# Wide graph layer: one more group of four target blocks summed by gathers instead of dense products

### What does this kernel compute?

```python
def _gcn_conv(x, W, b, src, dst, norm, n_nodes):
    m = x @ W
    msg = m[src] * norm[:, None]
    out = jax.ops.segment_sum(msg, dst, num_segments=n_nodes)
    return out + b
...
h = jax.nn.relu(_gcn_conv(x, W1, b1, src, dst, norm, n))    # l3a, 128 -> 256
h = jax.nn.relu(_gcn_conv(h, W2, b2, src, dst, norm, n))    # l3b, 256 -> 256
return _gcn_conv(h, W3, b3, src, dst, norm, n)              # l3c, 256 -> 128
```

### What was edited?

`LOWS[1]` goes from 24 to 28. In l3b the gather steps go from 17 x 5 + 18 = 103 to 17 x 6 + 18 = 120, and the dense groups from seven to six (blocks 24 to 27 leave). The tables of the steps grow accordingly. To make room, two scratch tiles of an earlier stage move into the space of `x`, and the tile `ones` is released with the tiles of the edge stage.

```diff
-LOWS = (16, 24)
+LOWS = (16, 28)
...
-        ones = sb("ones", [P, P])
...
         src_i = sb("src_i", [P, T], I32, edge_ctx)
+        ones = sb("ones", [P, P], F32, edge_ctx)
...
-                hot2 = sb("hot2", [P, 3, P], F32, c2)
+                hot2 = x_room[:, 0:3 * P].rearrange("p (q c) -> p q c", q=3)
                 edge1 = sb("edge1", [ED + 1, P], F32, c2)
-                row1 = sb("row1", [P, FD], F32, c2)
+                row1 = x_room[:, 3 * P:3 * P + FD]
```

### Where does the old version spend its time?

How to read it: one execution, slowest core, us unless ns; L and a number is a source line. 1 busy time by engine, 2 the same in 40 slices (tenths; PEclk the granted TensorE clock), 3 DMA queues, 4 the chain that set the end, 5 groups by cost and what they waited for, 6 DMA issues and landing times. The chain is left out here.

```text
span 4595.0 us, 82749 instructions
## 1 busy us (share of the span) xinstructions
PE 3792.4 (83%) x30748; PEld 2539.8 (55%) x30767; DVE 3061.2 (67%) x6135; ACT 1471.7 (32%) x3024; POOL 2800.8 (61%) x2361
## 2 busy tenths in 40 slices
PE   2887899899899824268887898699979989997999
PEld 2666788888888724234444444455544555554444
DVE  5899999999999957845555243455536666633665
ACT  0333566666556521100000000133224434412332
POOL 3667788888888700056663677477537657624773
PEclk6678999999989867689998999899999999998999
DMA  5344777777777731099996777699956556546997
GB/s 164 113 125 131 221 231 244 241 247 240 235 233 243 221 115 53 28 294 326 320 309 224 239 239 239 204 320 331 318 170 205 188 180 207 179 153 227 332 322 261
DMA packets 611991, 1019.31 MB, mean 222 GB/s; under 512 B 90372, under 2 KB 417056, under 8 KB 611208
## 3 DMA queue, kind: packets, MB, share of 16 engines
q1 hardware_dynamic: 475788, 773.72, 49.5%
q0 software_dynamic: 90848, 199.74, 14.9%
q10 hardware_dynamic: 44956, 40.55, 2.7%
HBM read 736.98 MB, written 276.75 MB: 221 GB/s over the span
## 5 line engine op out<-in xcount | busy, mean ns | idle before, releaser
L874 POOL DMA_INDIRECT x<-p_table,src_i x832 | 1204.7, 1448 | 391.1 <-issue 237.7
L1393 POOL DMA_INDIRECT rows_b<-x_table,low_src x552 | 579.8, 1050 | 587.2 <-POOLq L141 310.2
L1393 POOL DMA_INDIRECT rows_a<-h_table,low_src x412 | 447.1, 1085 | 238.1 <-issue 120.7
L856 ACT CAST st_cnt<-ps_mat 128x512 bf16<-128x512 f32 (+1 forms) x825 | 441.4, 591 | 442.8 <-PE ps_deg L771 379.1
L1472 PE MATMUL po_l3b<-mat_l3b,rows_b 128*128 128x512 f32 (+1 forms) x1372 | 564.3, 558 | 20.1 <-DMA mat_l3b<-weights_fwd 19.2
L1472 PE MATMUL po_l3a<-mat_l3a,rows_a 128*128 128x512 f32 (+1 forms) x882 | 375.4, 573 | 29.1 <-DMA mat_l3a<-weights_fwd 28.3
L1472 PE MATMUL po_l3c<-mat_l3c,rows_a 128*128 128x512 f32 (+1 forms) x882 | 376.5, 574 | 15.8 <-DMA mat_l3c<-weights_fwd 14.6
L1472 PEld LDWEIGHTS po_l3b<-mat_l3b,rows_b 128*128 128x128 f32 x1372 | 239.1, 193 | 239.0 <-issue 218.0
L786 PE MATMUL ps_mat<-rows_a,hot_s 128*128 128x128 bf16 x4851 | 360.9, 226 | 8.6
L601 DVE TENSOR_TENSOR rows_a<-rows_a,slots 128x1792 bf16<-128x1792 bf16 (+1 forms) x198 | 366.6, 1884 | 1.4
L1472 PE MATMUL po_l<-mat_l,rows_a 128*128 128x512 bf16 (+1 forms) x1323 | 291.7, 376 | 85.2 <-DVE mat_l L1712 84.4
(11 more groups left out here) (407 smaller groups left out, 7340.6 us busy)
## 6 DMA issues: line engine op xcount, KB each, us to landing
weights_fwd<-st_wt SPq DMA_DIRECT2D x396, 256.0 KB
mat_l<-counts_fwd SPq DMA_DIRECT2D x112, 896.0 KB
mat_l3a<-weights_fwd SPq DMA_DIRECT2D x56, 1792.0 KB
mat_l3c<-weights_fwd SPq DMA_DIRECT2D x56, 1792.0 KB
counts_rev<-st_cnt SPq DMA_DIRECT2D x588, 128.0 KB
rev_l<-counts_rev SPq DMA_DIRECT2D x84, 896.0 KB
mat_l3b<-weights_fwd SPq DMA_DIRECT2D x42, 1792.0 KB
counts_fwd<-st_cnt SPq DMA_DIRECT2D x396, 128.0 KB
```

The source lines that it names most:

```text
L856: nc.scalar.copy(st_cnt[:, q, :, j * 2 * P:j * 2 * P + n_col], ps_mat[:, f % 3, :].rearrange("p (d c) -> p d c", d=2)[:, :, 0:n_col]).then ...
L874: pool.indirect_dma_start(ring[:, j % RING, t * FD:(t + 1) * FD], None, p_table, bass.IndirectOffsetOnAxis(src_i[:, j * TH + t:j * TH + t ...
L1393: pool.indirect_dma_start(ring[:, j % RL, t, :], None, table, bass.IndirectOffsetOnAxis(low_src[:, j * TH + t:j * TH + t + 1].bitcast(U32), 0)
```

### How fast was the old version?

| | before |
|---|---|
| median of 3 runs | 4602.9 us (4598.59 to 4617.07) |
| profiled execution, its own time | 4596.79 us |
| profiled execution, span of the core | 4595.0 us |
| mean granted TensorE clock | 0.907 of full speed |
| TensorE (PE) busy over the span | 3792.4 us, 83% |
| VectorE (DVE) busy | 3061.2 us, 67% |
| ScalarE (ACT) busy | 1471.7 us, 32% |
| GpSimd (POOL) busy | 2800.8 us, 61% |

### Faster or slower?

Slower: a run takes 1.6% more time than it did.

| | before | after |
|---|---|---|
| median | 4605.3 us (8 runs) | 4682.0 us (4667.0 to 4688.0, 8 runs) |
| ratio, 95% interval | | 1.0158 (1.0141 to 1.0175) |
| span of the profiled execution | 4595.0 us | 4689.9 us |
| mean granted TensorE clock | 0.907 | 0.892 |
| TensorE busy | 3792.4 us | 3788.5 us |

The two dense spans of l3b are 775.5 and 852.9 us long: the wide layer alone became 77 us longer, which is the whole difference of the medians (76.7 us). From the last addition to the last dense pass it is about 75 us in both kernels.

A forecast was written before the change was run, and what follows sets the result against it. GpSimd's gathers (670 us) become the limit in l3b, closely followed by the ScalarE and VectorE loop (690 to 700 us, partly hidden); the stretch returns to about 687 us, so 4602 us, range 4574 to 4628 us.

The forecast's parts named there:

- TensorE as the limit before, and the size of what it saves: In l3b TensorE limits; 196 dense passes removed save about 91 us, 17 added steps cost 12 us, leaving 608 us.
- The price of the gathers: GpSimd in l3b: 1.38 us a gather, 5.5 us a step, 662 us for 120 steps, 670 us until the last sum.
- The step that failed: In l3b, gathers (670 us) and loop with stops (690 to 700 us) bring the stretch back to about 687 us.
- the loop with its stops: ScalarE scales, VectorE subtracts, ScalarE casts: 4.39 us a step, 10 us more at some 11 finished groups; 690 to 700 us.
- a ring of three steps: Buffer of gathered rows in l3b, said to hide part of the loop where it runs behind the gathers.
- A term that was missing: the clock: Dense passes in l3b were counted at 0.46 us each; the forecast had no term for a changed TensorE clock.
- The moved scratch tiles: The forecast said the change acts in the wide layer l3b only, so it gave these tiles no cost.
- The opposite case of the forecast: Gathers in l3b near 0.95 us, 5.0 us a step, stretch about 645 us, kernel 4561 us; over 0.5% faster: chance 0.25.
- The rival that the uneven places of the steps in a chunk cost the time: From a follow-up, not the forecast: even places in l3b make the changed kernel 25 us or more faster; no chance given.

### Why the forecast of no change was wrong

The forecast was 4602 us with a range up to 4628 us; the kernel took 4682 us.

**The main cause.** The dropped group took 90 us of dense passes from TensorE, but the 17 added steps asked more of the engines that prepare rows than they can give in the shorter stretch, and TensorE waited for them: its wait for split rows went from 10.9 to 86.5 us, the wait before the transposes from 27.7 to 52.4 us, and its clock fell. That it is the supply of rows is shown by halving it. With half of the gathers the changed kernel took 4618 us, with half of the scaling, subtracting and casting 4590 us, with both 4520 us, 162 us less than 4682 us and 90 us less than the kernel before beside it (4610 us). All TensorE products stayed in those kernels, and there the stretch of the steps was 597 us in place of 764 us.

**TensorE as the limit before, and the size of what it saves: right at full clock.** Full dense passes fell from 1034 to 839 in the recorded stretch, at 0.46 us 90 us; the products of 17 added steps cost 15 us (89.3 us for 103 steps before, 0.87 us each, where the forecast had 0.7 us). The forecast said 91 and 12 us, and 608 us for TensorE alone. With gathers and split halved the stretch was 597 us.

**The price of the gathers, 5.5 us a step and 662 us for 120 steps: right.** The 480 gathers took 521.0 us and 145.5 us of issue, 1.39 us each and 667 us in all, where 1.38 us and 662 us were forecast. They were not the limit alone: halving them gave less than halving the scaling and splitting of the rows.

**The step that failed: what the stops add to the gathers.** The forecast took the gathers (670 us) and the loop with its stops (690 to 700 us) as two limits side by side, let a ring of three steps hide part of the stops, and came out at 687 us. They take turns: the gathers run while the ring has room, and stand while the loop is stopped with the ring full. So the time that the gathers lose in the stops is added to their own. The sum is 521.0 + 145.5 + 97.5 = 764 us, the last term being GpSimd's wait before a full ring; the forecast had room for 17 to 30 us of that wait. Work and waits fill the stretch before too (447.1 + 120.7 + 117.3 us, nearly 687 us); what was wrong is how far the wait would shrink. Of the 117.3 us only 46.3 us were short waits between steps; 15.8 us lay at the first step and 55.2 us in seven waits of over 5 us at the stops. In the kernel after the short waits were used up to 11.3 us, the start still took 15.8 us, and the stops took 70.4 us in nine waits. An estimate from the kernel before alone, 662 us of gathers, 15.8 us at the start and 55.2 us in the stops, would have been 733 us, 46 us slower and not equal. That the stops are what costs was shown by doing the bias and relu of a finished group ahead of the steps: the pauses of over 12 us went (nine before that edit), the ring wait fell to 37.7 us and the kernel to 4627 us. So 43 us of the stretch (764 to 721 us), or 55 us of the medians, hang on these stops.

**The loop was said to hide partly behind the gathers; it held them up as well.** Halving it gave 92 us although all gathers stayed. 36 us of that were shorter waits before a full ring, and 37.5 us were shorter gathers, whose mean fell from 1087 to 1008 ns. The trace shows why a gather is slow. In the kernel after, 205 gathers began while VectorE was idle and none took over 0.95 us; 103 began during VectorE's last subtraction of the split, which reads the gathered rows and a split plane in SBUF, and 98 of them ended about 0.82 us behind its end, up to 1 us late. The 135 that began during its shorter subtractions ahead of that (0.48 us each, in fours) took 0.99 us on average. Of the 67.4 us by which all gathers exceeded 0.946 us, 59 us are in those 103. In the kernel with bias and relu moved ahead, the eight gathers that began during a VectorE instruction with one of two inputs in PSUM (the product's result times `dis`) all took 0.95 us, while seven of the eight that began during the addition of the bias, with both inputs in SBUF and as long, were late, by up to 1.05 us. This agrees with the Trainium skill, "GPSIMD Engine Reference", section "Key points", by which GpSimd shares its SBUF interfaces with VectorE and contends with VectorE instructions that have two SBUF inputs. It is read from start times; no run moved these instructions apart on purpose.

**A term that was missing: the clock.** The forecast left TensorE's passes at 0.46 us. They took 0.507 us, 38 us over 839 passes. The transposes (13.2 to 18.4 us) and the products of a group's own rows (23.8 to 29.5 us) add 11 us at equal counts, the step products about 4 us: some 53 us. The granted clock of the stretch was 0.91, and 0.98 before; it fell to 0.50 behind waits of TensorE. The account closes: -90 + 15 + 53 of work, + 76 + 25 of waiting, makes 79 us, against 78 us between the two windows. This part is read from the trace. Where the waits went (gathers and split both halved) the clock was at 0.97 and a pass at 398.2 / 837 = 0.476 us. Whether the slower passes added to the 77 us is not shown. That faster passes would largely have meant longer waits for rows is argued; it fits that with bias and relu moved ahead the kernel got 55 us faster with a dense pass still at 0.507 us, though TensorE's other work was 18 us shorter there.

**The moved scratch tiles: no cost, as assumed.** With 24 blocks and the moved tiles the ratio was 0.999 (0.9974 to 1.0006).

**The opposite case of the forecast** held that less matrix traffic would bring the gathers near 0.95 us. The mean stayed at 1087 ns although the DMA share fell from 0.58 to 0.52; in the kernel before, at 0.58, the 176 gathers that began while VectorE was idle took 0.95 us already. The rival that the uneven places of the steps in a chunk cost the time fell too: spread more evenly the kernel took 4674 us.

### What carries over to other kernels?

Work moved off the limiting engine pays only as long as the engines it moves to keep a reserve for the stops of the schedule. Sort the waits of such an engine before a full buffer: short ones between steps are reserve, long ones at a stop of its consumer are not, and are to be added to its own time. Here 46 us of 117 us were reserve, and 17 more steps asked for 94 us. The maximum of two averages does not show that. And expect TensorE's remaining work to cost more once there are gaps in it: a pass went from 0.46 to 0.507 us.

### What did the runs show of the hardware?

- Behind a wait of 2.62 us the granted clock stood at 0.50 for part of the dense passes: eight of them took 5.38 us, where eight others took 3.60 us.
- The length of a 128-row gather depends on what VectorE is doing when it starts. Begun with VectorE idle it took 0.95 us (205 gathers after, 176 before); begun during the last subtraction of the split it ended about 0.82 us behind the end of that 1.23 us instruction, 1.5 us long on average. The mean over all gathers follows the number and length of such meetings: 1087 ns before and after, 1117 ns with bias and relu moved ahead, 1008 ns with half of the split work, 991 ns with half of the gathers, where one of 240 began during the last subtraction, and 1038 ns with both halved.
- Two halvings gave more together than apart: 59 us and 82 us of the stretch alone, 167 us together.
